# Middle pass of a four-layer convolution kernel: two transposes moved from TensorE to the DMA engines

## The chip, the cores and the metric

The kernel runs on one core of a Trainium2 chip. The metric is the device time of one launch in microseconds. A core has TensorE (PE, matrix products and transposes into PSUM), VectorE (DVE), ScalarE (ACT), GpSimd (POOL), SyncE (SP, which here only issues DMAs) and 16 DMA engines. The engines run their own instruction streams in order and wait for one another by semaphores.

## The reference

x is a batch of 8192 images of 8 channels of 16 x 16, float32. Four residual layers follow one another; each normalises its input in four groups of channels first (`_gn`).

```python
x = x + _L0_conv_ref(_gn(x), ...)   # a tensor-train matrix over all 2048 values
x = x + _L1_conv_ref(_gn(x), ...)   # 3x3 convolution, batch norm over the batch, relu
x = x + _L2_conv_ref(_gn(x))        # clip to 0..1, two edge-aware blur steps, then > 0.5
x = x + _L3_conv_ref(_gn(x), ...)   # 3x3 convolution, batch norm over the batch, relu
```

In the third layer each of the two steps computes `filtered = blur(mask)`, `local_var = blur(mask * mask) - filtered * filtered`, `edge_weight = exp(-10 * local_var)` and `mask = edge_weight * filtered + (1 - edge_weight) * mask`, where `blur` is a 7 x 7 Gaussian for each channel.

## The kernel before

The batch is cut into 64 tiles of 128 images (one image in each partition, 2048 values in a row). Since a batch norm needs the statistics of the whole batch, there are three passes over all tiles, with images and convolution results in HBM between them. Pass 1 does layer 0 and the convolution of layer 1. Pass 2 (`pass_2`, the middle pass, which is all that the change touches) finishes layer 1, does layer 2 and the convolution of layer 3. Pass 3 finishes layer 3.

A product over pixels needs the pixels in the partitions, so data are turned between rows (an image in a partition) and columns (a pixel in a partition). Pass 1 does this by DMA transposes of float16 data: a value is split into a high and a low float16 part, and each part is turned (lines 470 and 478). Pass 2 before the change does it by TensorE transposes, a product with an identity matrix into PSUM.

Pass 2 is a software pipeline written out by hand. In slot t, TensorE works in this order:

- two blur units of tile t, `unit(t,0,0,0)` and `unit(t,0,0,1)`. A unit is half the outputs of a blur for half the channels: the product of the mask (line 895, bank f) and that of its square (line 901, bank q), eight units in a tile
- `conv` 0 and 1 of tile t-2, two quarters of the convolution of layer 3 (line 918), three float16 products for each block
- the transposes of `over`, the thresholded mask of tile t-1, back into rows (line 939, 16 of 128 x 128 in float16)
- two units more, then the transposes of the next tile's normalised image (line 957), then two units of the second blur step
- `conv` 2 and 3 of tile t-2
- the transposes of `x3hat`, the normalised third image of tile t-1, into columns (line 975, 16 of 128 x 128 in float32)
- the last two units.

`unit` waits until VectorE has taken the result of two units ago out of its banks (`diff_done`, `var_done`). Of VectorE's order these steps matter: after the first two updates of a slot it adds the rows of `over` to the image (`x3`, line 1149), later takes its statistics (1097, 1100), from which GpSimd makes the scale and shift (`root`) and ScalarE `x3hat` (1011). After `conv` 3 ScalarE copies its result (`copy_y3`, 1022) and VectorE takes eight statistics of it (1176), then does the differences of the last three units (1108, 1114), with `weighted` (1121) and `threshold` (1134) between them, and then four `x3_low` steps (1125), which make the low part of the turned third image. ScalarE's copies out of PSUM (1081) make the high part. The last VectorE step of a slot is the `threshold` for the second half of the channels, which ends `over`.

SyncE issues the DMAs of pass 2 on one queue: in a slot the load of y1, then after `x3_done` the load of x1 and the store of x3, then after `y3_done` the store of y3 and of its statistics.

Of the kernel before, what the change touches and what calls it, by code (L numbers as in the profile page):

```python
# [23 lines left out]
F16 = mybir.dt.float16  # L24
# [3 lines left out]
P = 128  # L28
# [679 lines left out]
def pass_2(nc, tiles, x1_d, y1_d, factor, offset, b_hi, b_lo, c_hi, c_lo, ident, ident16, x3_d, y3_d, stats_d):  # L708
# [9 lines left out]
    with ExitStack() as ctx:  # L718
        def sb(name, shape, dt=F32):
            return ctx.enter_context(nc.sbuf_tensor(name, shape, dt))  # L720
# [14 lines left out]
        x3hat = sb("p2_x3hat", [P, FEAT])  # L735
# [4 lines left out]
        weight = sb("p2_weight", [P, 4, UNIT])  # L740

        step = sb("p2_step", [P, 8, UNIT])
        over = sb("p2_over", [P, 2, C, P], F16)
        x3T_hi, x3T_lo = sb("p2_x3T_hi", [P, W, P], F16), sb("p2_x3T_lo", [P, W, P], F16)
# [18 lines left out]
        ps = ps[2:] + ps[:2]  # L763
        rows_ps = [bank[:].bitcast(F16) for bank in ps[2:]]
# [18 lines left out]
        tr_over = sem("p2_tr_over")  # L783
        x3_done = sem("p2_x3_done")
        x3hat_done = sem("p2_x3hat_done")
        tr_x3, x3_hi_done, x3_lo_done = sem("p2_tr_x3"), sem("p2_x3_hi"), sem("p2_x3_lo")
# [16 lines left out]

        @block.sync
        def _(sp):
# [3 lines left out]
            def slot(t):  # L809
# [75 lines left out]
        def _(pe):  # L885
# [19 lines left out]
            def conv(t, n):  # L905

                if n >= 2 and exists(t + 1, tiles):
                    pe.wait_ge(mask_in, t.times(4, n + 5))
                elif n >= 2 and exists(t - 1, tiles):
                    pe.wait_ge(x3_done, t.times(2, n - 3))  # L910
# [12 lines left out]
            def slot(t):  # L923
                cur, nxt, prv, old = (exists(t + k, tiles) for k in (0, 1, -1, -2))
# [3 lines left out]
                if old:  # L928
                    conv(t, 0)
                    conv(t, 1)  # L930
                if prv:
# [12 lines left out]
                if nxt:  # L944

                    pe.wait_ge(xhat_done, t.times(1, 2))
                    for j in range(4):
                        if j >= 2 and prv:
                            pe.wait_ge(x3_done, t.times(2, j - 3))
                        elif old:  # L950
                            pe.wait_ge(y3_done, t.times(4, j - 7))
                        else:
                            need(pe, mask_in, t.times(4, j + 1))
# [8 lines left out]
                if old:  # L962
                    conv(t, 2)
                    conv(t, 3)
                if prv:

                    pe.wait_ge(x3hat_done, t.times(1))
                    for j in range(4):
                        if old and (j >= 2 or not nxt):
                            pe.wait_ge(y3_done, t.times(4, j - 7))  # L970
                        elif nxt:
                            pe.wait_ge(mask_in, t.times(4, j + 5))
# [384 lines left out]
```

## Time and profile before

| | us |
|---|---|
| median of 3 runs | 6415.52 (6413.06 to 6416.44) |
| the profiled execution | 6415.08 |
| its span, first to last instruction | 6413.3 |
| PE busy | 5739.4 (89%) |
| DVE busy | 3475.8 (54%) |
| ACT busy | 2651.7 (41%) |
| POOL busy | 2027.6 (32%) |

The busy times are over the whole span. The passes have different limits, so they have to be read apart: pass 1 lies from about 60 to 3290 us of the span, pass 2 from about 3340 to 5900 us, pass 3 from about 5960 us to the end. In a timeline a row's duration is that of its whole group, and consecutive PE and DVE instructions overlap a little at their ends, so the work of a stretch is best read as the difference of two start times.

### The profile page before, as it was taken

Reading aid. Unit: us, or ns where it says so; the run is one execution under the profiler, and the core shown is the slowest. Engines: PE = TensorE matmul, PEld = TensorE weight load, DVE = VectorE, ACT = ScalarE, POOL = GpSimd, SP = SyncE. Lnnn points to the kernel's source line nnn. Section 1 sums busy time; section 2 is a strip of 40 time slices with the busy share of each in tenths; the row PEclk is TensorE's granted clock in tenths of the full one; section 3 lists DMA queues with packets and bytes.
Section 4 is the critical chain, followed back from the end, with each engine's and each line's share of the span. In section 5 each row is a group of like instructions: output and inputs, shape, how many; then the busy total and the mean of one; then the engine's idle time right before and its main releaser. Section 6 shows DMA issues by size and latency. Waiting matters only on the chain. (4 is left out here: it accounts for less than half of the span.)

```text
span 6413.3 us, 85204 instructions
## 1 busy us (share of the span) xinstructions
PE 5739.4 (89%) x28328; PEld 3036.1 (47%) x28328; DVE 3475.8 (54%) x6477; ACT 2651.7 (41%) x4163; POOL 2027.6 (32%) x2127
## 2 busy tenths in 40 slices
PE   7999999999999999999949999999999999997000
PEld 4454445444544445444525555555555555554000
DVE  5333333333333333333338888888888888886333
ACT  3111111111111111111127777777777777763777
POOL 2333333333433333333313333333333333331000
PEclk9999999999999999999979999999999999998555
DMA  2444434443443344434432333223333333321999
GB/s 55 100 111 120 100 99 108 119 104 99 106 119 106 99 104 118 109 100 103 112 109 93 112 107 111 106 106 106 106 106 106 106 109 110 110 86 70 420 425 405
DMA packets 662433, 817.47 MB, mean 127 GB/s; under 512 B 575496, under 2 KB 579848, under 8 KB 580104
## 3 DMA queue, kind: packets, MB, share of 16 engines
q1 hardware_dynamic: 662160, 813.78, 40.6%
q8 instruction: 177, 2.90, 0.2%
q14 instruction: 96, 0.79, 0.0%
HBM read 340.74 MB, written 338.69 MB: 106 GB/s over the span
## 5 line engine op out<-in xcount | busy, mean ns | idle before, releaser
L566 PE MATMUL p_tt<-tt_hi,p_xT_hi 128*128 128x512 f16 x4096 | 1553.1, 379 | 24.4 <-DMA p_xT_lo<-p_x_lo 19.6
L566 PE MATMUL p_tt<-tt_lo,p_xT_hi 128*128 128x512 f16 x4096 | 1552.9, 379 | 0.0
L566 PE MATMUL p_tt<-tt_hi,p_xT_lo 128*128 128x512 f16 x4096 | 1552.9, 379 | 0.0
L655 DVE SCALAR_TENSOR_TENSOR p_x<-p_tt,p_x 128x512 f32<-128x512 f32 x256 | 177.0, 692 | 1520.7 <-PE p_tt L566 1520.7
L895 PE MATMUL p_f<-p_mask,p_blur 128*128 128x512 f32 x2048 | 966.6, 594 | 0.9 <-ACT p_fsq L989 0.9
L901 PE MATMUL p_q<-p_sq,p_blur 128*128 128x512 f32 x2048 | 962.5, 592 | 1.0 <-ACT p_sq L1005 1.0
L599 ACT ACTIVATE p_x_hi<-p_hat 128x512 f16<-128x512 f32 x256 | 161.1, 629 | 1938.2 <-DVE p_hat L673 1927.2
L857 POOL TENSOR_TENSOR p_mask<-p_mask,p_step 128x512 f32<-128x512 f32 x256 | 326.8, 1277 | 1352.0 <-DVE p_step L1121 1350.2
L566 PEld LDWEIGHTS p_tt<-tt_hi,p_xT_hi 128*128 128x128 f16 x4096 | 400.9, 98 | 506.8 <-DMA p_xT_lo<-p_x_lo 19.9
L566 PEld LDWEIGHTS p_tt<-tt_hi,p_xT_lo 128*128 128x128 f16 x4096 | 400.9, 98 | 483.7 <-issue 0.7
L566 PEld LDWEIGHTS p_tt<-tt_lo,p_xT_hi 128*128 128x128 f16 x4096 | 400.9, 98 | 475.0 <-issue 0.6
L901 PEld LDWEIGHTS p_q<-p_sq,p_blur 128*128 128x128 f32 x2048 | 389.0, 190 | 491.1 <-issue 472.6
L528 POOL TENSOR_TENSOR p_x_var<-p_x_mv,p_eps 128x1 f32<-128x1 f32 x256 | 106.0, 414 | 1529.2 <-DVE p_x_mv L662 1529.2
L895 PEld LDWEIGHTS p_f<-p_mask,p_blur 128*128 128x128 f32 x2048 | 374.7, 190 | 400.4 <-issue 398.6
L610 ACT ACTIVATE p_x_hi<-p_hat 128x512 f16<-128x512 f32 x256 | 147.1, 621 | 702.7 <-DVE p_hat L646 702.7
L1121 DVE SCALAR_TENSOR_TENSOR p_step<-p_weight,p_step 128x512 f32<-128x512 f32 x512 | 339.5, 683 | 179.9 <-ACT p_weight L996 179.3
L989 ACT ACTIVATE p_fsq<-p_f 128x512 f32<-128x512 f32 x512 | 304.0, 594 | 310.2 <-PE p_f L895 310.2
L1243 ACT ACTIVATE p_relu<-p_y,offset,factor 128x256 f32<-128x256 f32 x512 | 370.2, 806 | 143.7 <-DMA p_y<-y_rows 143.7
L1016 ACT ACTIVATE p_relu<-p_y,offset,factor 128x256 f32<-128x256 f32 x512 | 391.7, 828 | 60.3 <-DMA p_y<-y_rows 55.4
L585 PE MATMUL p_cv<-conv_hi,p_x1T_hi 128*128 128x256 f16 (+2 forms) x1408 | 376.0, 279 | 19.2 <-ACT p_y L619 12.3
L585 PE MATMUL p_cv<-conv_lo,p_x1T_hi 128*128 128x256 f16 (+2 forms) x1408 | 385.2, 278 | 0.0
L585 PE MATMUL p_cv<-conv_hi,p_x1T_lo 128*128 128x256 f16 (+2 forms) x1408 | 375.2, 278 | 0.0
(119 smaller groups left out, 8946.1 us busy)
## 6 DMA issues: line engine op xcount, KB each, us to landing
x_rows<-p_x SPq DMA_DIRECT2D x128, 1024.0 KB, 6.2
y_rows<-p_y SPq DMA_DIRECT2D x128, 1024.0 KB, 4.1
p_y<-y_rows SPq DMA_DIRECT2D x128, 1024.0 KB, 7.0
p_x<-x_rows SPq DMA_DIRECT2D x128, 1024.0 KB, 7.4
p_x<-in_x_dram SPq DMA_DIRECT2D x64, 1024.0 KB, 8.5
out_dram<-p_relu SPq DMA_DIRECT2D x64, 1024.0 KB, 9.1
p_xT_hi<-p_x_hi SPq DMA_TRANSPOSE x256, 2.4
p_xT_lo<-p_x_lo SPq DMA_TRANSPOSE x256, 2.5
```

The costliest lines, as they stand in the source:

```text
L566: last = nc.tensor.matmul(tt_ps[n % 2][:], a[:, k, :], group(b[:, k, :], n), start=(k == 0 and i == 0), stop=(k == BLOCKS - 1 and i == 2))
L585: last = nc.tensor.matmul(cv_ps[n % 2][:, o:o + P * (j1 - j0)], a[:, w_in, :], b[:, P * j0:P * j1], start=(i == 0 and v == 0), stop=(i == ...
L599: act.activation(part_of(x1_hi, g), hat[:, (g + 1) % 2, :].rearrange("p (w k) -> p w k", w=W), ACT.Copy).then_inc(x1_hi_done, 1)
L610: act.activation(group(x_hi, g), hat[:, g % 2, :], ACT.Copy).then_inc(x_hi_done, 1)
L655: dve.scalar_tensor_tensor(group(x1[:], g).rearrange("p (n k) -> p n k", k=W), tt_ps[g % 2][:].rearrange("p (k n) -> p n k", k=W), 1.0 / T ...
L857: pool.tensor_tensor(m, m, step[:, u, :], ALU.add).then_inc(mask_done, 1)
L895: last = nc.tensor.matmul(f_ps[o][:], blur[:, h, P * o:P * o + P], flat(part(mask, t.place(2), cg, h)), start=(h == 0), stop=(h == 1))
L901: last = nc.tensor.matmul(q_ps[o][:], blur[:, h, P * o:P * o + P], flat(part(sq, it, cg, h)), start=(h == 0), stop=(h == 1))
L989: act.activation(fsq[:, u % 4, :], f_ps[o][:], ACT.Square).then_inc(fsq_done, 1)
L1016: return act.activation(relu[:, HW * c:HW * c + HW].rearrange("b (h w) -> b h w", w=W), ys[:, t.place(2), :, H * c:H * c + H].rearrange("b ...
L1121: dve.scalar_tensor_tensor(step[:, u, :], weight[:, u % 4, :], 1.0, step[:, u, :], ALU.min, ALU.mult).then_inc(step_done, 1)
L1243: last = act.activation(relu[:, t.place(4), HW * c:HW * c + HW].rearrange("b (h w) -> b h w", w=W), ys[:, t.place(4), :, H * c:H * c + H]. ...
```

## The change

Both transposes leave TensorE. `over` is turned by two DMA transposes into a new buffer `over_rows`, of 1024 columns each. The normalised third image is written by ScalarE in (w, channel and row) order into `x3hat`, split there into `x3_hi` (ScalarE) and `x3_lo` (VectorE) by groups of channels, both in SBUF, and each is turned by one DMA transpose of 2048 columns into `x3T_hi` and `x3T_lo`. ScalarE's exponential now overwrites `var`, which saves the buffer `weight`. The banks are no longer renumbered, since `over` needs none. The order of what stays is the same on every engine, and the blur products are the same. Line numbers of the changed kernel: x3hat 1013, x3_hi 1021, x3_lo 1129, x3 1154, conv 935, blur 911 and 917.

```diff
             if exists(t - 1, tiles):
+                    sp.wait_ge(over_done, t.times(2))
+                    sp.sem_inc(turn_clear, 1)
+                    need(sp, x3_done, t.times(2, -2))
+                    sp.sem_inc(turn_clear, 1)
+                    for o in range(2):
+                        sp.dma_start_transpose(out=over_rows[:, :, o, :], in_=flat(over[:, o])).then_inc(over_in, 16)
                     sp.wait_ge(x3_done, t.times(2))
                 if exists(f, tiles):
                     sp.dma_start(xs[:, f.place(4)], x1_d[f.times(1)]).then_inc(x_in[f.place(4)], 16)
                 if exists(t - 1, tiles):
                     sp.dma_start(x3_d[t.times(1, -1)], x3[:]).then_inc(x3_stored, 16)
+                    sp.wait_ge(x3_lo_done, t.times(4))
+                    sp.sem_inc(turn_clear, 1)
+                    need(sp, conv_done, t.times(4, -4))
+                    sp.sem_inc(turn_clear, 1)
+                    for out, rows in ((x3T_hi, x3_hi), (x3T_lo, x3_lo)):
+                        sp.dma_start_transpose(out=out[:], in_=rows[:].rearrange("p w k -> p (w k)")).then_inc(x3T_in, 16)
                 if exists(t - 2, tiles):
                     sp.wait_ge(y3_done, t.times(4, -4))
...
+                if n == 0:
+                    pe.wait_ge(x3T_in, t.times(32, 32))
                 steps = list(conv_steps(n))
                 for i, (w_in, j0, j1) in enumerate(steps):
-                    if w_in % 4 == 0 or i == 0:
-                        pe.wait_ge(x3_lo_done, t.times(4, max(n, w_in // 4) - 7))
...
-                    for j in range(2):
-                        if old:
-                            pe.wait_ge(x3_lo_done, t.times(4, j - 5))
-
-                        pe.wait_ge(over_done, t.times(2, j - 1))
-                        for k in range(8):
-                            last = nc.tensor.transpose(rows_ps[j][:, P * k:P * k + P], over[:, k % 2, CG * j + k // 2, :], ident16)
-                        last.then_inc(tr_over, 1)
...
-                        for k in range(4):
-                            last = nc.tensor.transpose(ps[j][:, P * k:P * k + P], blocks_of(x3hat[:])[:, :, 4 * j + k], ident)
-                        last.then_inc(tr_x3, 1)
...
+            def normalise_x3(t):
+                need(act, x3_lo_done, t.times(4))
+                act.wait_ge(rooted[1], t.times(1, 1))
+                for g in range(GROUPS):
+                    act.activation(part_of(x3hat, g), group(x3[:], g).rearrange("p (k w) -> p w k", w=W), ACT.Identity,
+                                   bias=shift[1][:, g:g + 1], scale=rstd[1][:, g:g + 1]).then_inc(x3hat_done, 1)
+
+            def high_x3(t):
+                need(act, x3T_in, t.times(32))
+                need(act, x3_lo_done, t.times(4))
+                for g in range(GROUPS):
+                    act.wait_ge(x3hat_done, t.times(4, g + 1))
+                    act.activation(part_of(x3_hi, g), part_of(x3hat, g), ACT.Copy).then_inc(x3_hi_done, 1)
...
-            def x3_low(t, j):
-                dve.wait_ge(x3_hi_done, t.times(4, j + 1))
-                dve.tensor_tensor(x3T_lo[:, 4 * j:4 * j + 4, :], ps[j][:].rearrange("p (k b) -> p k b", k=4),
-                                  x3T_hi[:, 4 * j:4 * j + 4, :], ALU.subtract).then_inc(x3_lo_done, 1)
+            def x3_low(t, g):
+                dve.wait_ge(x3_hi_done, t.times(4, g + 1))
+                need(dve, x3T_in, t.times(32))
+                dve.tensor_tensor(part_of(x3_lo, g), part_of(x3hat, g), part_of(x3_hi, g), ALU.subtract).then_inc(x3_lo_done, 1)
...
                 if prv:
                     need(dve, x3_stored, t.times(16, -16))
+                    need(dve, x3hat_done, t.times(4, -4))
+                    dve.wait_ge(over_in, t.times(32))
                     for j in range(2):
-                        dve.wait_ge(tr_over, t.times(2, j - 1))
-                        dve.tensor_tensor(x3[:, 1024 * j:1024 * j + 1024], rows_ps[j],
-                                          xs[:, (t - 1).place(4), 1024 * j:1024 * j + 1024], ALU.add).then_inc(x3_done, 1)
+                        at = slice(FEAT // 2 * j, FEAT // 2 * j + FEAT // 2)
+                        dve.tensor_tensor(x3[:, at], over_rows[:].rearrange("p c o b -> p (c o b)")[:, at],
+                                          xs[:, (t - 1).place(4), at], ALU.add).then_inc(x3_done, 1)
```

SyncE's list for one slot of the pass 2 loop before the change (x_rows and y_rows are the images and convolution results in HBM, p_x and p_y the tiles in SBUF):

```order
L814 ISA [waits p2_relu_done]
L814 DMA p_y<-y_rows 128x2048
L816 REGISTER_ALU
L818 DMA p_x<-x_rows 128x2048 [waits p2_x3_done]
L820 ISA
L820 DMA x_rows<-p_x 128x2048
L822 REGISTER_ALU
L823 DMA y_rows<-p_y 128x2048 [waits p2_y3_done]
L825 ISA [waits p2_y3_stats]
L825 DMA y_stats<-p_y_st 128x48
```

The same slot of SyncE's list after the change:

```order
L818 DMA p_y<-y_rows 128x2048
L820 REGISTER_ALU
L825 DMA_TRANSPOSE p_over_rows<-p_over 128x8x128 x2
L828 DMA p_x<-x_rows 128x2048
L830 ISA
L830 DMA x_rows<-p_x 128x2048
L831 REGISTER_ALU
L836 DMA_TRANSPOSE p_x3T_hi<-p_x_hi 128x16x128
L836 DMA_TRANSPOSE p_x3T_lo<-p_x_lo 128x16x128
L839 DMA y_rows<-p_y 128x2048
```

The two transposes of `over` now stand behind the load of y1, and those of the third image stand ahead of the store of y3, which they hold back.

TensorE before the change, between `conv` 3 and `unit(t,1,1,0)`:

```order
L918 MATMUL p_a<-conv_hi,p_x3T_lo 128x256
L967 REGISTER_ALU
L972 REGISTER_ALU [waits p2_x3hat_done]
L975 MATMUL p_b<-ident,p_x3hat 128x128 [waits p2_mask_in]
L975 MATMUL p_b<-ident,p_x3hat 128x128 x3
L972 REGISTER_ALU
L975 MATMUL p_b<-ident,p_x3hat 128x128 [waits p2_mask_in]
L975 MATMUL p_b<-ident,p_x3hat 128x128 x3
L975 MATMUL p_a<-ident,p_x3hat 128x128 [waits p2_y3_done]
```

TensorE after the change, in the same place:

```order
L935 MATMUL p_b<-conv_hi,p_x3T_lo 128x256
L73 REGISTER_ALU
L911 MATMUL p_f<-p_mask,p_blur 128x512 [waits p2_mask,p2_diff,p2_fsq]
L911 MATMUL p_f<-p_mask,p_blur 128x512
L917 MATMUL p_q<-p_sq,p_blur 128x512 [waits p2_sq1,p2_var]
```

The 16 transposes are gone and the unit follows the convolution directly.

TensorE after the change, at the beginning of `conv` 0, behind `unit(t,0,0,1)`:

```order
L917 MATMUL p_q<-p_sq,p_blur 128x512 [waits p2_sq0,p2_var]
L917 MATMUL p_q<-p_sq,p_blur 128x512
L935 MATMUL p_a<-conv_hi,p_x3T_hi 128x256 [waits p2_x3T_in]
L935 MATMUL p_a<-conv_lo,p_x3T_hi 128x256
L935 MATMUL p_a<-conv_hi,p_x3T_lo 128x256
```

Before, the same product waited for `x3_lo` of VectorE; now it waits until both DMA transposes of the third image have landed.

## Rows read from the trace of the kernel before

**Rows 1.** Stages of the span; columns as in its first line, (x) is instructions.
```profile
core 0: us, PE busy (x) PEld busy (x) DVE busy (x) ACT busy (x) POOL busy (x), PEclk, DMA share, GB/s
3340.00:5900.00 2560.00, 2533.67 (x11392) 1420.57 (x11392) 2066.22 (x3960) 1790.05 (x2802) 815.80 (x896) 1.00 0.30 104
```

**Rows 2.** Timeline of PE, one tile of pass 2: start, duration, instruction.
```profile
4600.74 1.88 PE L895 MATMUL p_f<-p_mask,p_blur 128*128 128x512 f32 x4
...
4607.61 0.27 PE L918 MATMUL p_b<-conv_hi,p_x3T_hi 128*128 128x256 f16 x1
...
4611.37 1.06 PE L939 MATMUL p_a<-ident,p_over 128*128 128x128 f16 x16
4612.26 1.94 PE L895 MATMUL p_f<-p_mask,p_blur 128*128 128x512 f32 x4
...
4631.56 1.06 PE L975 MATMUL p_b<-ident,p_x3hat 128*128 128x128 f32 x8
4632.46 1.07 PE L975 MATMUL p_a<-ident,p_x3hat 128*128 128x128 f32 x8
4633.36 1.88 PE L895 MATMUL p_f<-p_mask,p_blur 128*128 128x512 f32 x4
...
4640.23 1.88 PE L895 MATMUL p_f<-p_mask,p_blur 128*128 128x512 f32 x4
```

**Rows 3.** Timeline of DVE, the same tile; in brackets idle time ahead and its releaser.
```profile
4613.33 2.35 DVE L1149 TENSOR_TENSOR p_x<-p_a,p_x 128x1024 f32<-128x1024 f16 x2
...
4619.32 0.38 DVE L1100 BATCH_NORM_AGGREGATE p_mv<-p_st 128x2 f32<-128x6 f32 x4
...
4632.40 2.71 DVE L1176 BATCH_NORM_STATS2 p_y_st<-p_y 128x6 f32<-128x256 f32 x8 [3.91 <-ACT p_y L1022]
4635.02 0.68 DVE L1108 SCALAR_TENSOR_TENSOR p_step<-p_f,p_mask 128x512 f32<-128x512 f32 x1
...
4642.41 1.27 DVE L1125 TENSOR_TENSOR p_x3T_lo<-p_a,p_x3T_hi 128x512 f16<-128x512 f32 x2
```

**Rows 4.** Timeline of SyncE's queue at the last tile of pass 1.
```profile
3251.75 1.89 SPq L478 DMA_TRANSPOSE p_x1T_hi<-p_x_hi  x1
3253.68 2.57 SPq L478 DMA_TRANSPOSE p_x1T_lo<-p_x_lo  x1
3256.30 0.87 SPq L492 DMA_DIRECT2D y_rows<-p_y  x1
```

**Rows 5.** Landing of p_x1T_lo, 3250 to 3262 us, from its issue.
```profile
DMA to landing us min/median/max: 4.8/4.8/4.8
```

**Rows 6.** Waits from 3250 to 3262 us: total, times, longest.
```profile
PE p_cv L585 <- DMA p_x1T_lo<-p_x_lo: 6.9, 1, 6.9
```

**Rows 7.** DMA issues of the whole span: 512-column transposes of pass 1, us to landing.
```profile
p_xT_lo<-p_x_lo SPq DMA_TRANSPOSE x256, 2.5
```

**Rows 8.** Granted clock around that wait, PE alone: stretch, us, busy, PEclk, DMA share, GB/s.
```profile
3254.00:3256.00 2.00, 0.00 (x0) 1.00 1.15 210
3256.00:3258.00 2.00, 0.00 (x0) 0.73 1.26 266
3258.00:3260.00 2.00, 1.46 (x6) 0.50 0.95 397
...
3262.00:3264.00 2.00, 2.00 (x13) 0.56 0.00 0
```

**Rows 9.** Landing of the store into y_rows, 3250 to 3262 us.
```profile
DMA to landing us min/median/max: 4.6/4.6/4.6
```

**Rows 10.** Timeline of POOL, the tile of rows 2: the last step of root.
```profile
4621.23 0.31 POOL L848 TENSOR_TENSOR p_shift<-p_nmean,p_rstd 128x4 f32<-128x4 f32 x1
```

**Rows 11.** Timeline of ACT, the same tile.
```profile
4614.73 1.55 ACT L1016 ACTIVATE p_relu<-p_y,offset,factor 128x256 f32<-128x256 f32 x2
...
4623.60 2.92 ACT L1011 ACTIVATE p_x3hat<-p_x,p_shift,p_rstd 128x512 f32<-128x512 f32 x4
4626.42 0.57 ACT L989 ACTIVATE p_fsq<-p_f 128x512 f32<-128x512 f32 x1
```

More of the change, by code:

```diff
@@ L734, in pass_2 @@
         x3 = sb("p2_x3", [P, FEAT])
-        x3hat = sb("p2_x3hat", [P, FEAT])
+        x3hat = sb("p2_x3hat", [P, W, CH])
         mask = sb("p2_mask", [P, 2, 2, C, P])
@@ L802, in flat, with part_of @@
             return ap.rearrange("p c b -> p (c b)")
+        def part_of(rows, g):
+            return rows[:, :, CH // GROUPS * g:CH // GROUPS * g + CH // GROUPS]
         @block.sync
@@ L905, in conv @@
             def conv(t, n):
[L907 to L910, printed above, removed]
+                if n >= 2 and exists(t + 3, tiles):
+                    pe.wait_ge(mask_in, t.times(4, n + 13))
+                elif n < 2 and exists(t + 2, tiles):
+                    pe.wait_ge(mask_in, t.times(4, n + 9))
+                elif exists(t - 1, tiles):
+                    pe.wait_ge(y3_done, t.times(4, n - 3))
+                if n == 0:
+                    pe.wait_ge(x3T_in, t.times(32, 32))
                 steps = list(conv_steps(n))
                 for i, (w_in, j0, j1) in enumerate(steps):
-                    if w_in % 4 == 0 or i == 0:
-                        pe.wait_ge(x3_lo_done, t.times(4, max(n, w_in // 4) - 7))
                     at = P * (w_in - 1 + j0 - 4 * n)
@@ L923, in slot @@
             def slot(t):
-                cur, nxt, prv, old = (exists(t + k, tiles) for k in (0, 1, -1, -2))
+                cur, nxt, old = (exists(t + k, tiles) for k in (0, 1, -2))
                 if cur:
@@ L928, in slot @@
                 if old:
[L929 to L940 removed]
+                    conv(t - 2, 0)
+                    conv(t - 2, 1)
                 if cur:
@@ L947, in slot @@
                     for j in range(4):
-                        if j >= 2 and prv:
-                            pe.wait_ge(x3_done, t.times(2, j - 3))
-                        elif old:
+                        if old and j < 2:
                             pe.wait_ge(y3_done, t.times(4, j - 7))
+                        elif exists(t - 3, tiles):
+                            pe.wait_ge(y3_done, t.times(4, j - 11))
                         else:
@@ L962, in slot @@
                 if old:
[L963 to L972, printed above, removed]
-                        for k in range(4):
-                            last = nc.tensor.transpose(ps[j][:, P * k:P * k + P], blocks_of(x3hat[:])[:, :, 4 * j + k], ident)
-                        last.then_inc(tr_x3, 1)
+                    conv(t - 2, 2)
+                    conv(t - 2, 3)
                 if cur:
@@ L994, in weigh @@
                 act.wait_ge(var_done, t.times(8, u + 1))
-                need(act, step_done, t.times(8, u - 3))
-                act.activation(weight[:, u % 4, :], var[:, u % 4, :], ACT.Exp, scale=-10.0).then_inc(weight_done, 1)
+                act.activation(var[:, u % 4, :], var[:, u % 4, :], ACT.Exp, scale=-10.0).then_inc(weight_done, 1)
             def square(t, it, cg):
@@ L1005, in square, with normalise @@
                 act.activation(part(sq, it, cg), part(mask, t.place(2), cg), ACT.Square).then_inc(sq_done[it], 1)
-            def normalise(t, i, out, source, done):
-                act.wait_ge(rooted[i], t.times(1, 1))
+            def normalise(t):
+                need(act, tr_mask, t.times(4))
+                act.wait_ge(rooted[0], t.times(1, 1))
                 for g in range(GROUPS):
-                    last = act.activation(group(out, g), group(source, g), ACT.Identity, bias=shift[i][:, g:g + 1],
-                                          scale=rstd[i][:, g:g + 1])
-                last.then_inc(done, 1)
+                    last = act.activation(group(xhat[:], g), group(xs[:, t.place(4)], g), ACT.Identity, bias=shift[0][:, g:g + 1],
+                                          scale=rstd[0][:, g:g + 1])
+                last.then_inc(xhat_done, 1)
+            def normalise_x3(t):
[10 more added lines that the diff above has]
+                    act.activation(part_of(x3_hi, g), part_of(x3hat, g), ACT.Copy).then_inc(x3_hi_done, 1)
             def relu_y1(t, c):
@@ L1031, in slot @@
                 if nxt:
-                    need(act, tr_mask, t.times(4, 4))
-                    normalise(t + 1, 0, xhat[:], xs[:, (t + 1).place(4)], xhat_done)
+                    normalise(t + 1)
                 if cur:
@@ L1061, in slot @@
                 if prv:
-                    need(act, tr_x3, t.times(4, -4))
-                    normalise(t - 1, 1, x3hat[:], x3[:], x3hat_done)
+                    normalise_x3(t - 1)
                 if cur:
@@ L1078, in slot @@
                 if prv:
-                    for j in range(4):
-                        act.wait_ge(tr_x3, t.times(4, j - 3))
-                        act.activation(x3T_hi[:, 4 * j:4 * j + 4, :], ps[j][:].rearrange("p (k b) -> p k b", k=4),
-                                       ACT.Copy).then_inc(x3_hi_done, 1)
+                    high_x3(t - 1)
                 if cur:
```

16 lines of the change are left out of this document (8 added, 8 removed).

## The prediction

> **What bounds the kernel now.** I read the table of stages first, since the change touches pass 2 alone. There PE is busy for 2533.67 of 2560 us at the full granted clock, DVE for 2066.22, ACT for 1790.05 [rows 1]. The timeline of PE then gives one tile: from `unit(t,0,0,0)` at 4600.74 to the next at 4640.23, that is 39.49 us, and 64 of them are 2527 us [rows 2]. No gap stands in it, so pass 2 is bound by PE's instructions, and DVE with 2066/64 = 32.3 us a tile is the next. The reader is to see two things more. DVE has a long stretch without a pause at the end of the tile: `conv` 3 ends on PE at E = 4631.56 [rows 2], the statistics of y3 start at 4632.40, and the last `x3_low` ends at 4642.41 + 1.27 = 4643.68 [rows 3], 12.1 us after E. And what `x3_low` makes is needed by `conv` 0, which starts 4607.61 - 4600.74 = 6.87 us into the slot [rows 2]. Before the change this stretch was hidden: x3_low ended 3.45 us into the slot, 3.4 us ahead of its reader.
>
> **What is removed.** The transposes of `over` take 4612.26 - 4611.37 = 0.89 us of PE, those of `x3hat` 4633.36 - 4631.56 = 1.80 us [rows 2], together 2.69 us a tile or 172 us for 64 tiles. PE's own work is then 36.80 us. That is the most the change can give: 6415.1 - 172 = 6243 us. On DVE and ACT nothing is removed; the same number of steps of the same size stays, with SBUF in place of PSUM as a source. I cost that at nothing.
>
> **What is added: the turn of the third image.** `conv` 0 now waits for two DMA transposes of 2048 columns, issued when the last `x3_low` is done. Pass 1 has exactly this step, and its last tile shows it with nothing in the queue ahead: issued at 3251.75 and 3253.68 [rows 4], the second landing 4.8 us after its issue [rows 5], at 3258.5. So the pair takes 6.7 us, and PE sat idle for 6.9 us behind it [rows 6]. In pass 2 the queue is empty then too, since the x1 load and x3 store went out some 30 us earlier. I take 6.7. The bounds are about 2.5, the landing of a single transpose of 512 columns [rows 7], which is a quarter of the size, and 9, if something still stands ahead. The Trainium skill (DMA: Bandwidth & Descriptors, Latency and other measured facts) gives 261 GB/s as the measured rate of a DMA transpose with a non-contiguous middle dimension. The rows at the last tile show 210 GB/s while only the transposes run [rows 8]; by the page's figure the pair would land about 1 us earlier and the kernel would be some 60 us faster than I say. The trace has the same transfer, so its number stands.
>
> This closes a loop, counted from E: DVE's stretch 12.1 (it contains no PE wait that the change shortens; DVE waits at its start for `copy_y3`, then works through), issue and semaphores 0.1 at either end, 6.7 for the pair, so `conv` 0 starts at E + 19.0. Then PE's work up to the next E: `conv` 0 and 1 3.76 (4607.61 to 4611.37), and from 4612.26 to 4631.56 19.30 [rows 2], together 23.06. The loop is **42.1 us**. PE alone would be ready for `conv` 0 at E + 6.87 + 6.87 = E + 13.7, so it waits about 5.2 us a tile. Against 39.49 a tile costs 2.6 us more, 64 tiles 166 us.
>
> **What is added: the turn of `over`.** DVE waits for it ahead of `x3`, and everything behind that on DVE waits too, also the differences for `unit(t,0,1,0)`. The queue order decides. Behind the pair (6.7 after the last x3_low) now come the store of y3, held back by SyncE's new wait, and the y1 load, 1 MB each, and only then the two transposes of `over`. The store in the last tile was issued at 3256.30 and landed 4.6 us later [rows 4, 9], 2.4 us after the pair; I take 2.4 for each of the two. The transposes of `over` have half the columns of the pair, whose parts land 2.3 us apart, so 2.3 for both in a moving queue. Sum 0.1 + 6.7 + 2.4 + 2.4 + 2.3 = 13.9 us; with gaps where a transpose follows a copy, up to 15. From the start of `x3` to the moment at which the statistics are ready 6.4 us pass (4613.33 to 4619.70) [rows 3]; GpSimd's four small steps, the last ending at 4621.54 [rows 10], add about 2, a `relu` in front on ACT up to 1. `x3hat` took 4626.42 - 4623.60 = 2.8 us [rows 11]. It now reads its source with a stride. ACT's relu, which does that too, needs 1.55/2 us for only 256 values, and a `x3hat` step of 512 took 2.92/4 [rows 11], so the four steps lie between 2.8 and 6; I take 4.5. A square and DVE's differences of that unit are 0.6 + 1.2, the rest up to the last x3_low 4643.68 - 4632.40 = 11.3 [rows 3]. This second loop is 14.5 + 6.4 + 2 + 0.5 + 4.5 + 1.8 + 11.3 = **41.0 us**, between 38 and 44 by the bounds. It lies just under the first; where both are so close they push each other, and I add 0.25 us a tile, 16 us in all.
>
> The store of y3 lands at 0.1 + 6.7 + 2.4 = 9.2 us after the last x3_low, and ACT's next `copy_y3` 0 waits for it. `conv` 0 ends at 6.9 + 1.9 = 8.8, so this costs ACT 0.4 us where PE has two units in hand, nothing on the path.
>
> **The clock.** After 6.9 us without a matmul in pass 1 the granted clock fell to 0.5 (1.2 GHz) and was back at 2.4 GHz only shortly before 3264, with PE busy again from 3258.5 [rows 6, 8]: some 6 to 7 us at half rate, 3.4 us of work lost. The new wait of 5.2 us is shorter, so I expect such a fall in some tiles only. Between 0 and 3.4 us a tile I take 0.7, the most uncertain term: 45 us. The Trainium skill (TensorE: Matmul & The Clock Gate, HAM oscillation) describes this pattern, a DMA wait in each round after which TensorE starts at the lower clock every time. Followed to the letter it is the rival below.
>
> **Sum:** 6415.1 + 166 + 16 + 45 = 6642 us. The profiled execution is 0.4 us under the median, so I say **6642**.
>
> **The rivals.**
> 1. The wait is hidden and PE's cut comes through: faster. What would do it is a short landing of the pair. The first loop is 35.4 us plus the landing; below 4.1 us it is under 39.49, below 1.4 us the whole 172 us come in, so 6243 to 6400. For it: transposes of 512 columns land in 2.5 us [rows 7]. Against: the same size took 6.7 us. Chance 0.09. That landing and cut cancel within 0.2%: 0.04.
> 2. The clock falls in every tile, or the transposes of `over` come later than I sum (a gap of 2 us more, or an `x3hat` at its upper bound) so that the second loop leads at 44 to 45 us. Either gives 2 to 3 us a tile more than the first loop: 6415 + 64 x 4.6 to 6.3 = 6710 to 6820. For it: SyncE's issue of a transpose itself takes 1.9 and 2.6 us [rows 4], so the queue is not free behind it. Against: PE has units to run in the first part, which absorb some of a half clock. Chance 0.21.
> 3. PE's last two units of the tile, which now begin 1.8 us sooner after `conv` 3, wait for DVE instead of running, so that PE isn't shortened there as the change says. The first loop holds neither these units nor the removed transposes, so it stays 42.1 and the time is that of the forecast; only the 5.2 us of waiting would be spread over two places. It has no chance of its own.
>
> **How the numbers follow.** First loop with a mild clock loss, 6540 to 6700: chance 0.62. Rival 2, 6700 to 6830: 0.21. Rival 1, 0.09, and no change 0.04. Slower by less than 2% (6430 to 6540): 0.04. For 8 in 10 the range takes the first case, the part of rival 2 up to 6790 and a little below: 6530 to 6790. Differences under 0.2% (13 us) can't be told from no change here. Faster 0.09, same 0.04, slower 0.87.
>
> **What would show it.** In the profile after: an idle PE at line 935 released by the DMA of x3T_lo, about 5 us once a tile, 64 times; a tile of about 43 us in PE's timeline; the pair landing 6.5 to 7 us after the first issue; DVE idle at line 1154 behind the DMA of over_rows, about 2 to 4 us; granted clock of pass 2 under 1.00. The forecast is wrong if the pair lands in under 5 us, if the last x3_low comes much sooner than 12 us after `conv` 3, or if PE's idle time in pass 2 is found mainly in front of other lines.

## The result, and the profile after

| | before | after |
|---|---|---|
| median | 6415.98 us (6413.06 to 6418.51, 4 runs) | 6746.12 us (6745.11 to 6747.9, 4 runs) |
| span of the profiled execution | 6413.3 | 6744.5 |
| ratio, 95% interval | | 1.0515 [1.0497, 1.0533] |

The change makes the kernel 5.15% slower, 330 us or 5.2 us for each of the 64 tiles. The prediction was 6642 us, slower, with a range to 6790: the sign and the path were right, the size 104 us short.

All of it lies in pass 2, as the table of stages shows. The columns are those of [rows 1].

```profile
3340.00:6230.00 2890.00, 2545.99 (x9344) 1301.67 (x9344) 2131.14 (x3960) 1925.20 (x2801) 834.43 (x896) 0.92 0.47 127
```

The stretch is 2890 us long where it was 2560, for the same 3960 VectorE instructions. TensorE has 2048 instructions fewer and is still busy for 12 us more, because the granted clock is 0.92 and no longer 1.00. The waits of the same stretch (engine, line, what it waited for: us in total, times, longest) say where the idle time is:

```profile
DVE p_step L1124 <- ACT p_var L990: 528.3, 113, 9.2
...
PE p_a L935 <- DMA p_x3T_lo<-p_x_lo: 294.0, 64, 21.2
...
ACT p_y L1030 <- PE p_a L935: 465.0, 120, 13.9
...
ACT p_y L1030 <- DMA y_rows<-p_y: 38.1, 8, 4.8
...
DVE p_x L1154 <- DMA p_over_rows<-p_over: 28.2, 38, 10.2
...
PE p_f L911 <- issue: 26.0, 64, 0.5
```

TensorE now waits once in each tile for the low part of the third image: 64 times, mostly 4.1 to 4.6 us (the mean of 294/64 = 4.6 us holds one wait of 21.2 us at the end of the pass). Its timeline over one tile, from the end of `conv` 3 (the start of the unit behind it) to the next:

```profile
4743.62 1.88 PE L911 MATMUL p_f<-p_mask,p_blur 128*128 128x512 f32 x4
4745.51 1.95 PE L917 MATMUL p_q<-p_sq,p_blur 128*128 128x512 f32 x4
4747.94 1.96 PE L911 MATMUL p_f<-p_mask,p_blur 128*128 128x512 f32 x4 [0.48 <-issue]
...
4756.60 1.88 PE L917 MATMUL p_q<-p_sq,p_blur 128*128 128x512 f32 x4
4762.69 0.28 PE L935 MATMUL p_a<-conv_hi,p_x3T_hi 128*128 128x256 f16 x1 [4.21 <-DMA p_x3T_lo<-p_x_lo]
...
4765.39 0.42 PE L935 MATMUL p_a<-conv_hi,p_x3T_hi 128*128 128x256 f16 x1
...
4768.13 1.94 PE L911 MATMUL p_f<-p_mask,p_blur 128*128 128x512 f32 x4
...
4787.43 1.88 PE L911 MATMUL p_f<-p_mask,p_blur 128*128 128x512 f32 x4
```

So E = 4743.62, `conv` 0 starts at E + 19.07 (forecast 19.0), `conv` 0 and 1 take 4768.13 - 4762.69 = 5.44 us where they took 3.76 [rows 2], and the rest 19.30, as forecast. The same product of 256 columns takes 0.28 us at the start of `conv` 0 and 0.42 a little later. The granted clock says why (stretch, us, busy, PEclk, DMA share, GB/s; PE alone):

```profile
4758.00:4760.00 2.00, 0.48 (x2) 1.00 1.15 210
...
4762.00:4764.00 2.00, 1.31 (x9) 0.97 1.08 440
4764.00:4766.00 2.00, 2.00 (x14) 0.50 0.96 279
4766.00:4768.00 2.00, 2.00 (x12) 0.68 0.95 324
```

Between 4758.5 and 4762.7 TensorE does nothing, then it works 1.2 us at 2.4 GHz, and from about 4763.9 to 4767 it has 1.2 GHz.

This tile is one of the rarer kind. The clock falls in every one of the 62 steady tiles, but in 54 of them it does so during the wait, 1.4 to 2.6 us before `conv` 0 starts, and `conv` 0 and 1 then take 5.8 to 6.4 us (median 6.1) for 3.76; only in 8 does it fall after TensorE has started again, with 5.4 us. The tile ahead of the one shown is of the common kind, with 4724.32 - 4718.31 = 6.01 us:

```profile
4718.31 0.40 PE L935 MATMUL p_a<-conv_hi,p_x3T_hi 128*128 128x256 f16 x1 [4.57 <-DMA p_x3T_lo<-p_x_lo]
...
4724.32 1.94 PE L911 MATMUL p_f<-p_mask,p_blur 128*128 128x512 f32 x4
```

Its granted clock, in the columns of the table above:

```profile
4714.00:4716.00 2.00, 0.00 (x0) 1.00 1.22 152
4716.00:4718.00 2.00, 0.00 (x0) 0.52 1.11 265
4718.00:4720.00 2.00, 1.69 (x7) 0.50 1.09 430
```

The mean tile is 44.4 us.

What TensorE waits for stands in the timelines of VectorE and SyncE, in the first tile again:

```profile
4753.15 2.49 DVE L1129 TENSOR_TENSOR p_x_lo<-p_x3hat,p_x_hi 128x512 f16<-128x512 f32 x4
...
4769.48 0.69 DVE L1124 SCALAR_TENSOR_TENSOR p_step<-p_var,p_step 128x512 f32<-128x512 f32 x1 [8.03 <-ACT p_var L990]
4770.85 2.88 DVE L1154 TENSOR_TENSOR p_x<-p_over_rows,p_x 128x1024 f32<-128x1024 f16 x2 [0.68 <-DMA p_over_rows<-p_over]
```

```profile
4755.88 1.72 SPq L836 DMA_TRANSPOSE p_x3T_hi<-p_x_hi  x1
4757.65 2.77 SPq L836 DMA_TRANSPOSE p_x3T_lo<-p_x_lo  x1
4760.62 0.68 SPq L839 DMA_DIRECT2D y_rows<-p_y  x1
4761.48 0.33 SPq L841 DMA_DIRECT2D y_stats<-p_y_st  x1
4762.01 0.97 SPq L818 DMA_DIRECT2D p_y<-y_rows  x1
4763.25 5.49 SPq L825 DMA_TRANSPOSE p_over_rows<-p_over  x2
```

The last `x3_low` ends at 4753.15 + 2.49 = 4755.64, that is E + 12.0; the pair is issued at once, and its second part lands 5.0 us after its own issue (view of this tile's DMA), at 4762.65: 6.8 us after the first issue. The first loop is there step by step.

### The profile page after: what moved, and what is told of

It reads as the page before. It is cut to its first block and busy times, and to the rows that moved or that the text cites. A ratio compares the mean times of both kernels' runs of the same rounds, so it can differ in the third digit from the quotient of the medians.

```text
span 6744.5 us, 81301 instructions
## 1 busy us (share of the span) xinstructions
PE 5751.1 (85%) x26280; PEld 2916.3 (43%) x26280; DVE 3540.2 (52%) x6477; ACT 2787.6 (41%) x4163; POOL 2046.2 (30%) x2127
## 5 line engine op out<-in xcount | busy, mean ns | idle before, releaser
L873 POOL TENSOR_TENSOR p_mask<-p_mask,p_step 128x512 f32<-128x512 f32 x256 | 344.1, 1344 | 1579.8 <-DVE p_step L1124 1578.0
L1124 DVE SCALAR_TENSOR_TENSOR p_step<-p_var,p_step 128x512 f32<-128x512 f32 x512 | 340.1, 685 | 528.5 <-ACT p_var L990 528.3
L935 PE MATMUL p_a<-conv_hi,p_x3T_hi 128*128 128x256 f16 (+2 forms) x704 | 266.1, 378 | 294.0 <-DMA p_x3T_lo<-p_x_lo 294.0
L990 ACT ACTIVATE p_var<-p_var 128x512 f32<-128x512 f32 x512 | 319.5, 625 | 170.2 <-DVE p_var L1117 170.1
```

Source lines behind the costliest of these rows:

```text
L873: pool.tensor_tensor(m, m, step[:, u, :], ALU.add).then_inc(mask_done, 1)
L935: last = nc.tensor.matmul(ps[n][:, at:at + P * (j1 - j0)], a[:, w_in, :], b[:, P * j0:P * j1], start=(i == 0 and v == 0), stop=(i == len(s ...
L990: act.activation(var[:, u % 4, :], var[:, u % 4, :], ACT.Exp, scale=-10.0).then_inc(weight_done, 1)
L1124: dve.scalar_tensor_tensor(step[:, u, :], var[:, u % 4, :], 1.0, step[:, u, :], ALU.min, ALU.mult).then_inc(step_done, 1)
```

## The experiments

All are compared with the kernel before on the same chip. Diffs are against the changed kernel unless said otherwise.

**One part alone: only `over` by DMA.** The kernel before with `over`'s part of the change and nothing else.

```diff
-                        for k in range(8):
-                            last = nc.tensor.transpose(rows_ps[j][:, P * k:P * k + P], over[:, k % 2, CG * j + k // 2, :], ident16)
...
+                    for o in range(2):
+                        sp.dma_start_transpose(out=over_rows[:, :, o, :], in_=flat(over[:, o])).then_inc(over_in, 16)
```

> From the kernel before: only the thresholded mask is turned by DMA, the third image stays on TensorE. Theory (the loop through the turn of the third image sets the changed kernel's tile): without that turn no new wait is on PE's path, and the 0.89 us of PE work a tile that go away come through, 64 x 0.89 = 57 us: about 6360 us, a tile of 38.6 us. Rival (the late rows of over hold DVE and set the tile): DVE idles at x3 and the tile stays at 39.5 or grows to 41: 6415 to 6510 us.

Measured: 6365.89 us (6365.59 to 6367.39), ratio 0.9922 [0.9906, 0.9939], a gain of 50 us. Two successive units behind `conv` 1 in TensorE's timeline give the tile: 4741.47 - 4702.87 = 38.60 us, the 39.49 of before less the 0.89 removed.

```profile
4702.87 1.94 PE L901 MATMUL p_f<-p_mask,p_blur 128*128 128x512 f32 x4
...
4741.47 1.94 PE L901 MATMUL p_f<-p_mask,p_blur 128*128 128x512 f32 x4
```

64 tiles of 0.89 us would be 57 us; no run says where the other 7 are. The turn of `over`, with a free queue, is hidden. The slowdown isn't its doing.

**The other part alone: only the third image by DMA.** The changed kernel with `over` back on TensorE.

```diff
-                    for o in range(2):
-                        sp.dma_start_transpose(out=over_rows[:, :, o, :], in_=flat(over[:, o])).then_inc(over_in, 16)
...
+                        for k in range(8):
+                            last = nc.tensor.transpose(rows_ps[j][:, P * k:P * k + P], over[:, k % 2, CG * j + k // 2, :], ident16)
+                        last.then_inc(tr_over, 1)
```

> From the changed kernel: only the third image is turned by DMA, over goes back to TensorE (0.89 us a tile, right behind conv 1, inside the loop). Theory: the loop is the same and longer by up to 0.9 us: 44.4 to 45.3 us a tile, 6745 to 6805 us, PE idle about 4.5 us a tile for x3T_lo. Rival (the transposes of over in the queue are the cause): without them the time falls by 100 us or more, to 6640 or less.

Measured: 6748.49 us (6744.14 to 6752.36), ratio 1.0518 [1.05, 1.0535], the same as with both. The whole loss belongs to the turn of the third image. TensorE's 0.89 us for `over` come back without a cost to be seen in the total; the loop has them too, but the granted clock in the middle of pass 2 (4000 to 5500 us) is 0.96 instead of 0.93, and `conv` 0 and 1 take 5.2 us in the median tile instead of 6.1. The mean tile is 44.4 us in both.

**The price of the clock: TensorE kept busy through the wait.** 24 products that nobody reads fill the wait before `conv` 0; they write to the bank that `conv` 0 overwrites.

```diff
                 if n == 0:
+                    for _ in range(24):
+                        nc.tensor.matmul(ps[0][:, 0:3 * P], ident16, c_hi[:, 0:3 * P], start=True, stop=True)
                     pe.wait_ge(x3T_in, t.times(32, 32))
```

> The changed kernel with 24 matmuls of 384 columns (about 3.9 us, results thrown away) in front of conv 0's wait, so that TensorE isn't idle there. Theory (the lower clock behind the wait costs 1.7 to 2.3 us a tile): granted clock 1.00 all through pass 2, conv 0 and 1 back at 3.8 us, a tile of about 42.2 us, 6590 to 6625 us. Rival (the clock costs nothing, since DVE, ACT or the queue is late anyway): the same time as the changed kernel, 6746 us.

Measured: 6608.75 us (6607.97 to 6610.56), ratio 1.0301 [1.0283, 1.0318]. More work, and 137 us less. Start of the unit after `conv` 3 in two tiles, and the filling between:

```profile
4721.67 1.96 PE L911 MATMUL p_f<-p_mask,p_blur 128*128 128x512 f32 x4
...
4736.14 4.06 PE L931 MATMUL p_a<-conv_hi,ident 128*128 128x384 f16 x24
4740.40 0.28 PE L937 MATMUL p_a<-conv_hi,p_x3T_hi 128*128 128x256 f16 x1 [0.20 <-DMA p_x3T_lo<-p_x_lo]
4744.18 1.94 PE L911 MATMUL p_f<-p_mask,p_blur 128*128 128x512 f32 x4
...
4763.69 1.95 PE L911 MATMUL p_f<-p_mask,p_blur 128*128 128x512 f32 x4
```

The tile is 4763.69 - 4721.67 = 42.02 us, and `conv` 0 and 1 are back at 3.78 us. That is the first loop of the prediction (42.1) as it is without a clock loss. The clock's share is (6746.12 - 6608.75)/64 = 2.15 us a tile.

**The high part turned early.** It is ready before the low one; only the low part then remains between the last `x3_low` and `conv` 0.

```diff
-                    sp.wait_ge(x3_lo_done, t.times(4))
+                    sp.wait_ge(x3_hi_done, t.times(4))
                     sp.sem_inc(turn_clear, 1)
                     need(sp, conv_done, t.times(4, -4))
                     sp.sem_inc(turn_clear, 1)
-                    for out, rows in ((x3T_hi, x3_hi), (x3T_lo, x3_lo)):
-                        sp.dma_start_transpose(out=out[:], in_=rows[:].rearrange("p w k -> p (w k)")).then_inc(x3T_in, 16)
+                    sp.dma_start_transpose(out=x3T_hi[:], in_=x3_hi[:].rearrange("p w k -> p (w k)")).then_inc(x3T_in, 16)
+                    sp.wait_ge(x3_lo_done, t.times(4))
+                    sp.sem_inc(turn_clear, 1)
+                    sp.dma_start_transpose(out=x3T_lo[:], in_=x3_lo[:].rearrange("p w k -> p (w k)")).then_inc(x3T_in, 16)
```

> The changed kernel, with the high part of the third image turned as soon as ScalarE has made it; only the low part is issued after the last x3_low. Theory: the landing after the last x3_low falls from 6.9 to about 4.7 us, PE's wait to 2.4 us, too short for the clock to fall, so a tile of 12.1 + 4.9 + 23.1 = 40.1 us: 6430 to 6470 us. Rival (the second loop through the transposes of over and x3hat follows closely, as 41 to 42 us in the prediction): 6510 to 6560 us.

Measured: 6468.31 us (6466.98 to 6471.86), ratio 1.0082 [1.0065, 1.0099]: 278 us less than the changed kernel, by the order of one wait. In TensorE's timeline:

```profile
4669.23 0.28 PE L937 MATMUL p_a<-conv_hi,p_x3T_hi 128*128 128x256 f16 x1 [1.55 <-DMA p_x3T_lo<-p_x_lo]
```

Behind such a wait the clock stays up. But about every fourth tile waits longer, and there it falls: of 14 waits of 2.3 to 2.4 us, 13 have `conv` 0 and 1 at 5.2 to 5.4 us for 3.77. One of them:

```profile
4748.88 0.28 PE L937 MATMUL p_a<-conv_hi,p_x3T_hi 128*128 128x256 f16 x1 [2.41 <-DMA p_x3T_lo<-p_x_lo]
```

The theory had called 2.4 us too short for a fall; its time came out right because most waits were 1.55 us. In the middle of pass 2 the clock is 0.99. The edit pays twice, about 2.6 us of loop in the usual tile (39.4 us for the 42.0 with the wait filled) and most of the 2.15 of the clock: the mean tile is 40.0 us.

**The store of y3 ahead of the pair.** In the changed kernel it stands behind it, and in the tile shown first ScalarE's copy starts after 4.78 us of idle time that the profile puts down to it.

```diff
+                if exists(t - 2, tiles):
+                    sp.wait_ge(y3_done, t.times(4, -4))
+                    sp.dma_start(y3_d[t.times(1, -2)], y3[:].rearrange("p w k -> p (w k)")).then_inc(y3_stored, 16)
...
                     sp.wait_ge(x3_lo_done, t.times(4))
```

> The changed kernel with the store of y3 and its statistics issued ahead of the wait for x3_low, so that they don't stand between the turns of x3 and over, and ScalarE's copy doesn't wait for the store. Theory (loop through conv 0 and the clock): unchanged, 6730 to 6750 us. Rival (queue behind the turn is part of the cost): 1 to 2.4 us a tile less, 6590 to 6680 us.

Measured: 6741.54 us (6740.32 to 6743.99), ratio 1.0509 [1.0491, 1.0526]. The wait that was to go is still there. Over the same stretch of pass 2 ScalarE's copies now wait for `conv` alone:

```profile
ACT p_y L1031 <- PE p_a L936: 503.1, 128, 13.6
```

Before the edit it was 465.0 us in 120 waits for the convolution and 38.1 in 8 for the store, in sum the same 503.1 us in 128. `conv` 0 starts so late that its result comes when the store lands or later; in the tile shown first, one of the 8, the two lie about 0.2 us apart. The store is not on the path, because the late convolution stands there.

**The convolution one slot later.** `x3T_hi` and `x3T_lo` get two places, and `conv` and all that follows it work on tile t - 3. This takes the pair's landing out of TensorE's loop; the order on SyncE stays.

```diff
-        x3T_hi, x3T_lo = sb("p2_x3T_hi", [P, W, P], F16), sb("p2_x3T_lo", [P, W, P], F16)
+        x3T_hi, x3T_lo = sb("p2_x3T_hi", [P, 2, W, P], F16), sb("p2_x3T_lo", [P, 2, W, P], F16)
...
-                    conv(t - 2, 0)
-                    conv(t - 2, 1)
+                    conv(t - 3, 0)
+                    conv(t - 3, 1)
```

> The changed kernel with the convolution of layer 3 one slot later (tile t-3 in slot t) and x3T in two buffers, so that conv 0 has a whole tile's time until the turn has landed. DMA order unchanged: the transposes of over still stand behind those of the third image, the store of y3 and the load of y1. The first loop is gone. Theory: the second loop (last x3_low, 15.2 us until x3 starts, 14.8 until the differences of the fifth unit, 12.5 to the last x3_low) sets the tile then, at most 42.5 us and less as far as DVE's waits in it were for the conv: 40.5 to 42.5 us, 6480 to 6610 us, DVE idle at x3 for over_rows. Rival (only conv 0's wait cost time): PE-bound at 36.8 to 37.5 us a tile, 6245 to 6300 us.

Measured: 6714.37 us (6712.76 to 6717.49), ratio 1.0467 [1.0449, 1.0484]. Theory and rival both missed. The wait before `conv` 0 is gone, yet a tile still takes 44.2 us. What stopped the engines there, ScalarE, VectorE and TensorE in turn:

```profile
4746.03 1.08 ACT L1030 ACTIVATE p_y<-p_a 128x512 f32<-128x512 f32 x2 [5.71 <-DMA y_rows<-p_y]
```

```profile
4747.66 0.69 DVE L1124 SCALAR_TENSOR_TENSOR p_step<-p_var,p_step 128x512 f32<-128x512 f32 x1 [4.41 <-ACT p_var L990]
4751.09 2.36 DVE L1154 TENSOR_TENSOR p_x<-p_over_rows,p_x 128x1024 f32<-128x1024 f16 x2 [2.73 <-DMA p_over_rows<-p_over]
```

```profile
4709.91 3.75 PE L911 MATMUL p_f<-p_mask,p_blur 128*128 128x512 f32 x4 [3.96 <-issue]
...
4754.15 3.75 PE L911 MATMUL p_f<-p_mask,p_blur 128*128 128x512 f32 x4 [3.72 <-issue]
```

The last `x3_low` ended at 4735.1. SyncE then issued the pair, and only at 4741.04 the store of y3; ScalarE's first copy waited for that until 4746.03, VectorE for ScalarE, and TensorE idled 3.7 us. Its clock fell here instead, 1.4 us before the wait ended (3.75 us for four products of 1.88). The changed kernel, the one with the third image alone, the one with the store first and this one all have mean tiles of 44.2 to 44.4 us, although their loops aren't the same; all four have a fall of the clock in nearly every tile. Why they come out alike no run separates, so among these four a difference of nothing is weak evidence on any single term. This reading was open: the store's landing, or `over`'s turn behind it, 2.73 us.

**Late convolution, store of y3 ahead of the pair.** The same edit that had brought nothing above, on the run just told.

> The late convolution with the turn of x3 still ahead of over's (the run before), but with the store of y3 and its statistics issued ahead of the wait for the last x3_low. In the late convolution run a tile took 43.9 us with two waits after the last x3_low (4735.07): ScalarE 5.71 us for the y3 store, which SyncE had issued only at 4741.04 behind the pair of transposes, and VectorE 2.73 us for over_rows, whose transposes were issued at 4743.99, 9 us after the last x3_low. Theory: what sets that tile is the second loop, led through SyncE's order: last x3_low, 5.7 us of issuing the pair, then the y3 store, the load, and over's turn (5.0 issue, 7.1 to the add). With the store out of the way over's transposes are issued about 2 us earlier (4741.9), x3 is added at about 4749.0 in place of 4751.09, so a tile comes to 41.8, and TensorE's wait of 3.72 us to 1.7; if that little wait keeps its clock up, another 2 us less. So 6480 to 6600 us. Rival: the y3 store's landing alone held the loop through ScalarE, and over's turn is hidden once it is gone: 6320 to 6420. Third: neither matters, as with the same edit on the changed kernel: 6700 to 6720.

Measured: 6471.55 us (6469.42 to 6477.1), ratio 1.0088 [1.0072, 1.0105]: 243 us less, 3.8 us a tile, 8 us under the theory's range. `over` is what is left of the second loop: VectorE's wait for it has grown, as it should when the wait in front of it goes.

```profile
4723.27 2.36 DVE L1155 TENSOR_TENSOR p_x<-p_over_rows,p_x 128x1024 f32<-128x1024 f16 x2 [4.78 <-DMA p_over_rows<-p_over]
```

A tile takes 39.8 us (two stores of y3's statistics start at 4701.78 and 4741.58), and the clock is 0.99. So in the late convolution run, where `conv` 0 is done early and nothing but the store held ScalarE, its lateness was on the path, and the fall of the clock with it (how the 3.8 us divide between them no run separates); the rival (6320 to 6420) is out, since `over`'s turn still holds the loop.

**High part early, store of y3 ahead.** The same edit once more, on the early high part.

> The high part turned early (6468.31 us), with the store of y3 and its statistics issued ahead of the turn. There a tile took 40.3 us; over's transposes were issued at 4709.22 behind the low part (1.92), the y3 store (0.94) and the load, and the add of x3 waited 2.47 us for them. Theory: with the first loop shortened, it is the second loop through over's turn that sets the tile, so every us by which over's transposes are issued earlier counts: 1.1 to 1.3 us a tile, 70 to 83 us, so 6385 to 6400 (range 6370 to 6420). Rival: the low part's turn before convolution 0 still sets the tile, and the order of the store makes no difference, as on the changed kernel: 6460 to 6475.

Measured: 6464.17 us (6461.63 to 6465.21), ratio 1.0074 [1.0058, 1.0091], 4 us less than without it. My theory missed and its rival held. VectorE's wait for `over_rows` went from 2.47 to 0.17 us, and TensorE's before `conv` 0 stayed at 1.55 (tiles of 39.4 us in the usual case in both): the first loop alone sets this tile. The wait for `over` had been slack.

**Late convolution, `over`'s turn ahead of the pair.** The pair of tile t - 2 is issued in the next slot behind `over`'s two transposes, since with two places nobody needs it at once.

```diff
+                if exists(t - 2, tiles):
+                    sp.wait_ge(x3_lo_done, t.times(4, -4))
+                    sp.sem_inc(turn_clear, 1)
+                    need(sp, conv_done, t.times(4, -12))
+                    sp.sem_inc(turn_clear, 1)
+                    for out, rows in ((x3T_hi, x3_hi), (x3T_lo, x3_lo)):
+                        sp.dma_start_transpose(out=out[:, t.place(2)], in_=rows[:].rearrange("p w k -> p (w k)")).then_inc(x3T_in, 16)
```

> As the kernel with the late convolution, and the turn of the third image is issued behind that of over in the next slot, so that over is first in an empty queue. Theory: both loops are broken, PE's 36.8 us are the tile, with small waits 37 to 37.8: 6250 to 6310 us, faster than both kernels. Rival (DVE's own 33 us and its waits for ACT leave a loop longer than PE): 38.5 to 40 us a tile, 6350 to 6450 us.

Measured: 6326.95 us (6325.09 to 6327.75), ratio 0.986 [0.9844, 0.9877]. Both turns by DMA, and 1.4% faster than before the change; 17 us above the theory's range. TensorE is the bound again, but its tile is not 36.80 us:

```profile
4695.89 1.88 PE L913 MATMUL p_f<-p_mask,p_blur 128*128 128x512 f32 x4
4697.78 1.96 PE L919 MATMUL p_q<-p_sq,p_blur 128*128 128x512 f32 x4
4700.12 1.96 PE L913 MATMUL p_f<-p_mask,p_blur 128*128 128x512 f32 x4 [0.39 <-issue]
```

Three starts 1.89 and 2.34 us apart, where each such group of four is otherwise 1.72 behind the one before. From `conv` 3's end to `conv` 0 that makes 14.6 to 14.7 us instead of 13.74; the tile is 4733.56 - 4695.89 = 37.67.

**The square and the differences ahead of the copies.** On the run before. ScalarE and VectorE do their steps for unit(t,1,0,1) before the copies and the statistics of y3, which wait for `conv` 3.

```diff
+                if cur:
+                    square(t, 1, 1)
+                    fsquare(t, 1, 0, 1)
                 if old:
                     copy_y3(t - 3, 2)
                     copy_y3(t - 3, 3)
-                if cur:
-                    square(t, 1, 1)
-                    fsquare(t, 1, 0, 1)
...
                     differences(t, 1, 0, 0)
+                    differences(t, 1, 0, 1)
```

> The fastest version so far (late convolution, over's turn ahead of x3's, 6326.95 us), with one more edit: ScalarE takes the square of the mask and the square of f of unit(t,1,0,1) before its last two copies of y3 in place of after them, and VectorE takes the differences of that unit before the statistics of y3 in place of behind them. In the run before, TensorE alone set the tile: 14.70 us from the end of convolution 3 to convolution 0, 3.76 and 19.30, in sum 37.76, where the transposes' removal should have left 36.80. The 0.96 us more lie in the first unit behind convolution 3: its second product waits for ScalarE's square (4734.25 + 1.05, behind the copy at 4733.76), and the next unit waits for VectorE's differences (4737.11 + 0.68, behind the statistics, 2.71, behind that copy). Theory: the transposes of x3hat had covered these two steps; with the steps ahead of the copies a tile takes 36.8 to 36.9, so 6326.95 - 64 x 0.9 to 0.96 = 6265 to 6272 us (range 6255 to 6285). Rival: the loss is TensorE's own, on the change from the convolution's products to those of the blur, and the order on the other engines has no part in it: 6320 to 6330. Second rival: VectorE (33.4 us a tile) or ScalarE, whose copies now come later, becomes the bound and little is gained: 6290 to 6320.

Measured: 6270.84 us (6269.73 to 6272.66), ratio 0.9776 [0.9759, 0.9792].

```profile
4664.39 1.88 PE L913 MATMUL p_f<-p_mask,p_blur 128*128 128x512 f32 x4
4666.11 1.88 PE L919 MATMUL p_q<-p_sq,p_blur 128*128 128x512 f32 x4
4667.83 1.88 PE L913 MATMUL p_f<-p_mask,p_blur 128*128 128x512 f32 x4
...
4701.19 1.88 PE L913 MATMUL p_f<-p_mask,p_blur 128*128 128x512 f32 x4
```

The starts are 1.72 us apart and the tile is 4701.19 - 4664.39 = 36.80 us, the prediction's figure for TensorE's own work. 64 tiles of it would be 172 us less than before the change; 144 are seen, and the pipeline that is one slot longer is the likely place of the rest, which no run separates.

## Why the prediction was right and where it wasn't

- **The bound moves from TensorE to the loop over VectorE and the pair's landing: right.** Forecast E + 19.0 to `conv` 0, found E + 19.07 in the tile shown; the stretch on VectorE 12.1, found 12.0; the pair 6.7, found 6.8; the loop 42.1, found 42.02 where the clock was held up. The high part's early turn and the late convolution take this loop apart as it says.
- **The clock: the mis-sized term.** The step "I expect such a fall in some tiles only ... I take 0.7" is the one that failed. The wait was forecast near its size (5.2, found 4.2, since TensorE comes to it about 1 us later than forecast), but the clock fell in every steady tile, at 2.15 us a tile by the run with the filled wait: 137 us instead of 45. This makes 92 of the missing 104 us. It is the first half of rival 2, whose 6710 to 6820 holds the result. "0 to 3.4" did hold the value; the nearest row [rows 6, 8] showed a fall after one wait of 6.9 us, and I took a shorter wait as a reason for a rarer fall, which no row had shown. I also misread the size of that fall: 1.2 GHz lasted to about 3263.8 [rows 8], but TensorE was busy only from 3258.5, so it lost half of 5.3 us, 2.6 and not 3.4. That is what a fall during the wait costs in the changed kernel too (2.0 to 2.6 us). Rival 2 has a slip as well: 2 to 3 us above the first loop give 6710 to 6773, not 6820; the result lies in either. The page that I set beside it (the Trainium skill, TensorE: Matmul & The Clock Gate, HAM oscillation) describes a wait in each round with the lower clock after it every time, and here the trace agrees: a fall in each of 62 steady tiles, mean clock 0.92.
- **The rest, 11 us:** the first loop and the allowance were 182 us together; the filled run shows 193 over the kernel before.
- **The second loop: it lies just under the first, as said, by other parts.** From the last `x3_low` to the add of x3 15.2 us (4755.64 to 4770.85, forecast 14.5), `x3hat` 4.74 us for four (forecast 4.5). But VectorE does not idle 2 to 4 us at line 1154: 28.2 us in all. It had already stopped a step earlier, 8.03 us at line 1124, for ScalarE, whose two copies came late behind `conv` 0 and 1, late themselves and at half clock. So VectorE's long wait is a consequence of the first loop. I had costed the store at 0.4 us of ScalarE's time; in the tile shown it came 0.2 us behind `conv` 0, and the run with the store ahead shows no ScalarE time saved.
- **TensorE's own work, 36.80 us: true of the instructions, not of the changed order.** The prediction asked what hides what is added, but not what the removed transposes had hidden. They had covered ScalarE's copies and square, and VectorE's statistics and differences, behind `conv` 3. Without them the next unit comes 0.9 to 1.0 us late (in the changed kernel 14.70 us of start-to-start time from E for 13.74, which there shortens only the wait; a tile of 37.67 for 36.80 in the run with `over` first). So the "most that the change can give" was overstated by about 0.9 us a tile until the order on ScalarE and VectorE is changed too. Rival 3 named the place, with VectorE as the engine; it had put no price on it where TensorE is the bound.
- **Rival 1 (a landing short enough to hide) is out** by 6.8 us.

## What to carry to other kernels

When work moves from an engine to a DMA, follow the result to its reader: a landing of 7 us costs nothing where the reader has a slot in between, and the whole loop where it hasn't; here two places for the turned image, the urgent transposes first in the queue, and two steps taken ahead of a wait turned +5.2% into -2.2% with the same transposes. If the bound engine then waits in each round, price its clock for each round, not for some. And ask of what is removed which waits it had covered.

## What the runs showed of the hardware that I had not expected

- In these loops the clock fell with waits of 4.2 us (TensorE before `conv` 0), 3.7 us (late convolution) and, in 13 of 14 tiles, 2.4 us (high part early), and stayed up behind 1.55 us. With 4.2 us it mostly fell during the wait, as after the 6.9 us of [rows 6], and in 8 of 62 tiles 1.1 to 1.2 us after TensorE had started again; one fall cost 2.0 to 2.6 us in the first case and 1.7 in the second.
- The two transposes of `over` occupy SyncE's queue for 5.49 us when a store and a load of 1 MB were issued just ahead, and for 2.61 us when nothing was: the issue time of a transpose is no constant. The line of the run with `over` first:

```profile
4711.66 2.61 SPq L825 DMA_TRANSPOSE p_over_rows<-p_over  x2
```

- ScalarE's four steps of `x3hat` took 4.74 us with the source read at a stride, 2.92 us for the same number of elements without it [rows 11].
- The same edit (the store of y3 first) was worth 5 us, 4 us and 243 us on three kernels that differ in which loop leads. The wait that the profile put down to it was 4.78 us in the first and 5.71 us in the third: the length of a wait doesn't tell its worth. Ask what would have held the engine had its named releaser come early; in the first it was the convolution, in the third nothing.
